# One pool of eight PSUM banks, and work of VectorE moved to ScalarE and GpSimd, in a two-layer fp32 model kernel

## The edit

One choice of bank over all eight replaces the four rings: each step takes the bank that came free first. Normalisations A, C and D are applied by ScalarE as scale and bias; B stays on VectorE. For D the root mean square of the normalised rows is worked out from the variance, so the squares on ScalarE and the rescaling on VectorE go. The quantiser's product with the inverse scale and its rounding subtraction move to GpSimd, and one rounding buffer takes the place of two. The rotary sum and the low part of its split move to GpSimd, the high part to ScalarE; the first mixer's gate product moves to GpSimd too. The last half's squares have a semaphore of their own. ORDER is replaced by another string over the same tracks, in which the weights' quantisation is in five steps instead of one (both strings are left out here).

```diff
-RINGS = dict(score=(0, 1), max=(2, 3), value=(4,), side=(5, 6, 7))
...
+        out["weights",] = [v for n in range(3) for v in [("fp4_quant", n, part) for part in range(QUANT_PARTS)] + [("fp4_turn", n)]] + [("rope_weights",)]
...
-        out += [("stats", "D", b, c), ("norm", "D", b, c), ("rms", b, c), ("rescale", b, c), ("turn", "D", b, c)]
+        out += [("stats", "D", b, c), ("norm", "D", b, c), ("turn", "D", b, c)]
...
-        first = min(n for n, s in enumerate(steps) if s[0] == "max")
-        last = max(n for n, s in enumerate(steps) if s[0] == "weigh")
         free_from, bank = dict.fromkeys(range(8), -1), {}
         for n, s in enumerate(steps):
-            keys, ring, until = self.banks(s)
+            keys, until = self.banks(s)
             for key in keys:
-                bank[key] = min(RINGS[ring] if first <= n <= last or ring != "side" else range(8), key=free_from.get)
+                bank[key] = min(free_from, key=free_from.get)
                 assert free_from[bank[key]] < n or until == s
                 free_from[bank[key]] = at[until]
...
+                mean, variance = mv[b][c][:, :, 0], mv[b][c][:, :, 1]
+                if stage == "D":
+                    both = spread_of[b][c]
+                    nc.gpsimd.tensor_scalar(both[:, 0, :], variance, 1.0, 0.0, ALU.mult, ALU.add)
+                    link(nc.gpsimd.tensor_scalar(both[:, 1, :], variance, LN_EPS, 0.0, ALU.add, ALU.add))
+                    nc.gpsimd.tensor_tensor(both[:], both[:], halves[:], ALU.pow).then_inc(s_roots[b][c], 1)
+                    return
+                if stage == "B":
+                    link(nc.gpsimd.tensor_scalar(veps[b][c][:], variance, LN_EPS, 0.0, ALU.add, ALU.add))
+                    nc.gpsimd.tensor_tensor(rstd[b][c][:], veps[b][c][:], half_neg[:], ALU.pow).then_inc(s_rstd[b][c], 1)
+                    return
+                nc.gpsimd.tensor_scalar(shift[b][c][:], mean, -1.0, 0.0, ALU.mult, ALU.add)
+                link(nc.gpsimd.tensor_scalar(veps[b][c][:], variance, LN_EPS, 0.0, ALU.add, ALU.add))
+                link(nc.gpsimd.tensor_tensor(rstd[b][c][:], veps[b][c][:], half_neg[:], ALU.pow))
+                nc.gpsimd.tensor_tensor(shift[b][c][:], shift[b][c][:], rstd[b][c][:], ALU.mult).then_inc(s_rstd[b][c], 1)
...
             def glu(b, ct):
-                if b == 0:
-                    return
                 pool.wait_ge(s_scan, CT * b + ct + 1)
                 pool.wait_ge(s_sz, 4 * b + 2 * ct + 2)
                 nc.gpsimd.tensor_tensor(drive[:, ct, :], drive[:, ct, :], sz[:, ct, :], ALU.mult).then_inc(s_glu, 1)
...
+            def quant(part, *what):
 
                 src, n, done, _ = quantized(*what)
-                k = n_round[0] % 2
-                n_round[0] += 1
-                pool.wait_ge(s_round, n_round[0])
-                nc.gpsimd.tensor_tensor(blocks(src), blocks(qr[k][:, 0:n]), spread_out(bscale[k], n), ALU.mult).then_inc(done, 1)
-
-            def fp4_quant(n):
-                quant_end("w", n)
+                k = n_quant[0]
+                if part == 1:
+                    pool.wait_ge(s_inverse, k + 1)
+                    if k:
+                        pool.wait_ge(s_round, k)
+                    nc.gpsimd.tensor_tensor(blocks(qa[:, 0:n]), blocks(src), spread_out(binv, n), ALU.mult).then_inc(s_scaled, 1)
+                elif part == QUANT_PARTS - 1:
+                    rounded = qr
+                    pool.wait_ge(s_round, k + 1)
+                    link(nc.gpsimd.tensor_tensor(rounded[:, 0:n], rounded[:, 0:n], qm[:, 0:n], ALU.subtract))
+                    nc.gpsimd.tensor_tensor(blocks(src), blocks(rounded[:, 0:n]), spread_out(bscale[k % 2], n), ALU.mult).then_inc(done, 1)
+                    n_quant[0] += 1
...
+            def rope_split(b, c):
+                h = slice(c * BANK, (c + 1) * BANK)
+                n = 2 * b + c + 1
+                pool.wait_ge(s_rturn, n)
+                nc.gpsimd.tensor_tensor(rsum[:], rsum[:], rot[:], ALU.add).then_inc(s_rsum, 1)
+                pool.wait_ge(s_rhi, n)
+                nc.gpsimd.tensor_tensor(rsplit[b][:, 1, h], rsum[:], rsplit[b][:, 0, h], ALU.subtract).then_inc(s_rope, 1)
...
+            def norm(stage, b, c):
+                if stage == "B":
+                    return
+                act.wait_ge(s_rstd[b][c], seq(stage) + 1)
+                for t in range(TH):
+                    ins = nc.scalar.activation(xn[b][:, c * TH + t, :], x[:, b * TB + c * TH + t, :], ACT.Identity,
+                                               bias=shift[b][c][:, t:t + 1], scale=rstd[b][c][:, t:t + 1])
+                ins.then_inc(s_norm[b][c], 1)
...
+            def rope_split(b, c):
+                act.wait_ge(s_rsum, 2 * b + c + 1)
+                nc.scalar.copy(rsplit[b][:, 0, c * BANK:(c + 1) * BANK], rsum[:]).then_inc(s_rhi, 1)
...
-            def rms_of(b, c):
-                act.wait_ge(s_norm[b][c], seq("D") + 1)
-                for t in range(c * TH, (c + 1) * TH):
-                    ins = nc.scalar.activation(junk[:, t % TH * P:t % TH * P + P], xn[b][:, t, :], ACT.Square,
-                                               accum_out=ssq[:, b * TB + t:b * TB + t + 1])
-                link(ins)
-                act.sem_inc(s_ssq, 1)
...
             def norm(stage, b, c):
-                dve.wait_ge(s_rstd[b][c], seq(stage) + 1)
-                for t in range(TH):
-                    ins = nc.vector.tensor_scalar(xn[b][:, c * TH + t, :], x[:, b * TB + c * TH + t, :], mv[b][c][:, t, 0:1],
-                                                  rstd[b][c][:, t:t + 1], ALU.subtract, ALU.mult)
-                ins.then_inc(s_norm[b][c], 1)
+                if stage == "B":
+                    dve.wait_ge(s_rstd[b][c], seq(stage) + 1)
+                    for t in range(TH):
+                        ins = nc.vector.tensor_scalar(xn[b][:, c * TH + t, :], x[:, b * TB + c * TH + t, :], mv[b][c][:, t, 0:1],
+                                                      rstd[b][c][:, t:t + 1], ALU.subtract, ALU.mult)
+                    ins.then_inc(s_norm[b][c], 1)
+                if stage != "D":
+                    return
+                deviation, inverse = spread_of[b][c][:, 0, :], spread_of[b][c][:, 1, :]
+                factor = rstd[b][c]
+                dve.wait_ge(s_roots[b][c], 1)
+                link(nc.vector.tensor_tensor(rms[:], deviation, inverse, ALU.mult))
+                link(nc.vector.tensor_scalar(rms[:], rms[:], RMS_EPS, None, ALU.add))
+                link(nc.vector.reciprocal(rinv[:], rms[:]))
+                link(nc.vector.tensor_tensor(factor[:], rinv[:], inverse, ALU.mult))
+                nc.vector.scalar_tensor_tensor(out=shift[b][c][:], in0=mv[b][c][:, :, 0], scalar=-1.0, in1=factor[:],
+                                               op0=ALU.mult, op1=ALU.mult).then_inc(s_rstd[b][c], 1)
...
                 src, n, done, count = quantized(*what)
+                k = n_quant[0]
+                scale, grid = bscale[k % 2], qm[:, 0:n]
+                small = (slice(None), slice(0, n // BLOCK))
                 if part == 0:
                     quant_ends.append((done, count))
-                k = len(quant_ends) - 1
-                scale, rounded = bscale[k % 2], qr[k % 2]
-                small = (slice(None), slice(0, n // BLOCK))
-                if part:
-                    dve.wait_ge(s_own["dve"], quant_count[-1])
-                elif k >= 2:
-                    dve.wait_ge(*quant_ends[k - 2])
-                if part == 0:
-
+                    if k >= 2:
+                        dve.wait_ge(*quant_ends[k - 2])
+                    if k:
+                        dve.wait_ge(s_scaled, k)
                     link(nc.vector.tensor_reduce(bmax[small], blocks(src), AX, ALU.max, apply_absolute_value=True))
                     link(nc.vector.tensor_scalar(scale[small], bmax[small], 1.0 / 6.0, 1e-12, ALU.mult, ALU.max))
-                    ins = nc.vector.reciprocal(binv[small], scale[small])
-                elif part == 1:
-                    ins = nc.vector.tensor_tensor(blocks(qa[:, 0:n]), blocks(src), spread_out(binv, n), ALU.mult)
+                    nc.vector.reciprocal(binv[small], scale[small]).then_inc(s_inverse, 1)
                 elif part == 2:
-
-                    link(nc.vector.tensor_scalar(qm[:, 0:n].bitcast(I32), qa[:, 0:n].bitcast(I32), EXPONENT, None, ALU.bitwise_and))
-                    ins = nc.vector.tensor_scalar(qm[:, 0:n], qm[:, 0:n], 1.0, ROUND, ALU.max, ALU.mult)
+                    dve.wait_ge(s_scaled, k + 1)
+                    if k:
+                        dve.wait_ge(*quant_ends[k - 1])
+                    link(nc.vector.tensor_scalar(grid.bitcast(I32), qa[:, 0:n].bitcast(I32), EXPONENT, None, ALU.bitwise_and))
+                    nc.vector.tensor_scalar(grid, grid, 1.0, ROUND, ALU.max, ALU.mult).then_inc(s_grid, 1)
                 elif part == 3:
```

(76 more changed lines are left out.)

74 lines of the change are left out of this document (26 added, 48 removed).

## The program it belongs to

```python
x = x + _L0_attn_ref(_layernorm(x), ...)   # A: conv, h = g*h + (1-g)*x, y*silu(z) + D*x, projection
x = x + _L0_ffn_ref(_layernorm(x), ...)    # B
x = x + _L1_attn_ref(_layernorm(x), ...)   # C: causal softmax(q k + q_rope k_rope) v, W_o
x = x + _L1_ffn_ref(_layernorm(x), ...)    # D

def fp4_quant_dequant(x):                  # in B, of x, of the weights and of the hidden layer
    xb = x.reshape(shape[:-1] + (shape[-1] // BLOCK, BLOCK))         # BLOCK = 16
    scale = jnp.maximum(jnp.max(jnp.abs(xb), axis=-1, keepdims=True) / 6.0, 1e-12)
    xn = xb / scale
    idx = jnp.searchsorted(_MID, jnp.abs(xn))
    return (_GRID[idx] * jnp.sign(xn) * scale).reshape(shape)

def _ternary_linear(x, w):                 # in D
    alpha = jnp.mean(jnp.abs(w))
    w_t = jnp.sign(w) * (jnp.abs(w) > 0.5 * alpha)
    rms = jnp.sqrt(jnp.sum(x * x, axis=-1, keepdims=True)) / jnp.sqrt(d)
    return jnp.einsum('bsd,fd->bsf', x / (rms + EPS), w_t)
```

## Baseline

| | before |
|---|---|
| time, median of 3 | 543.18 us |
| the profiled execution's own time | 543.68 us |
| its span | 541.9 us |
| TensorE busy (PE) | 435.5 us, 80% |
| VectorE busy (DVE) | 417.9 us, 77% |
| ScalarE busy (ACT) | 268.8 us, 50% |
| GpSimd busy (POOL) | 117.6 us, 22% |
| mean granted TensorE clock | 0.934 |

### Profiler output for the unedited kernel

How to read it: one execution, slowest core, us unless ns; L and a number is a source line. 1 busy time by engine, 2 the same in 40 slices (tenths; PEclk the granted TensorE clock), 3 DMA queues, 4 the chain that set the end, 5 groups by cost and what they waited for, 6 DMA issues and landing times.

```text
span 541.9 us, 7913 instructions
## 1 busy us (share of the span) xinstructions
PE 435.5 (80%) x2653; PEld 209.1 (39%) x2653; DVE 417.9 (77%) x836; ACT 268.8 (50%) x552; POOL 117.6 (22%) x151
## 2 busy tenths in 40 slices
PE   1943156697899779877978999999779899999887
PEld 1513134344344225322433444663233333335265
DVE  6977868878898996999889877788696877373054
ACT  1620012243575514616614667666467366867773
POOL 7910211301211610400311011322110202020131
PEclk9975757888999998899979999999999999999999
DMA  6200000058138210000000470302840000000001
GB/s 160 62 1 0 0 1 0 1 129 195 28 97 195 61 39 2 1 0 1 2 1 0 106 172 2 74 2 70 185 98 1 2 0 2 1 2 21 0 2 59
DMA packets 30343, 24.03 MB, mean 44 GB/s; under 512 B 4832, under 2 KB 30048, under 8 KB 30304
## 3 DMA queue, kind: packets, MB, share of 16 engines
q1 hardware_dynamic: 29792, 23.46, 18.0%
q10 hardware_dynamic: 512, 0.07, 0.1%
HBM read 6.67 MB, written 4.19 MB: 20 GB/s over the span
## 4 chain that ended last, share of the span: by engine, by line
PE 52%; DVE 31%; ACT 6%; issue 5%; POOL 3%; DMA 2%; SPq 1%; ACTq 0%; DVEq 0%; POOLq 0%
PE bank L1056 47%; DVE mx L974 7%; DVE my L974 6%; PE bank L1063 3%; ACT probs L716 3%; DVE xn L809 2%; DVE drive L836 1%; DVE bst L800 1%; DVE qm L882 1%; POOL rstd L536 1%; DVE bscale L875 1%; POOL probs L588 1%; DVE qm L881 1%; PE bank L1145 1%; DVE bmax L874 1%
## 5 line engine op out<-in xcount | busy, mean ns | idle before, releaser
L716 ACT ACTIVATE probs<-bank 128x512 f32<-128x512 f32 (+1 forms) x304 | 162.2, 575 | 80.0 <-PE bank L1056 77.7
L974 DVE TENSOR_REDUCE mx<-bank 128x1 f32<-128x512 f32 (+3 forms) x216 | 134.2, 663 | 31.3 <-PE bank L1056 30.3
L1056 PE MATMUL bank<-Ks,Qs 120*128 120x512 f16 (+3 forms) x384 | 114.3, 338 | 24.7 <-DVE mx L974 12.7
L1056 PE MATMUL bank<-Qs,Ks 121*128 121x512 f16 (+3 forms) x384 | 102.4, 331 | 11.3 <-ACT probs L716 7.9
L588 POOL TENSOR_SCALAR_AFFINE_SELECT probs<-probs 128x512 f32<-128x512 f32 x64 | 45.5, 712 | 173.2 <-ACT probs L716 173.2
L1056 PE MATMUL bank<-probs,vaug 128*32 128x512 f32 (+3 forms) x768 | 81.6, 502 | 1.3 <-POOL probs L588 1.0
L1056 PEld LDWEIGHTS bank<-Ks,Qs 120*128 120x128 f16 x384 | 37.3, 98 | 84.0 <-DVE mx L974 44.1
L1056 PEld LDWEIGHTS bank<-Qs,Ks 121*128 121x128 f16 x384 | 31.8, 98 | 92.0 <-ACT probs L716 72.9
L974 DVE TENSOR_REDUCE my<-bank 128x1 f32<-128x384 f32 (+3 forms) x88 | 52.5, 639 | 3.4 <-PE bank L1056 2.4
L1056 PE MATMUL bank<-mask_qk,identb 128*128 128x128 bf16 x256 | 50.9, 225 | 0.0
L1063 PE MATMUL bank<-ident,xn 128*128 128x128 f32 x80 | 15.3, 322 | 29.7 <-DVE xn L809 15.1
(11 more groups left out here) (160 smaller groups left out, 635.6 us busy)
## 6 DMA issues: line engine op xcount, KB each, us to landing
Qs<-rsplit SPq DMA_DIRECT2D x48, 128.0 KB
Ks<-rsplit SPq DMA_DIRECT2D x48, 128.0 KB
split_scratch<-split SPq DMA_DIRECT2D x24, 128.0 KB, 2.4
Qs<-split_scratch SPq DMA_DIRECT2D x16, 96.0 KB
Ks<-split_scratch SPq DMA_DIRECT2D x16, 96.0 KB
out_dram<-x SPq DMA_DIRECT2D x4, 256.0 KB, 2.3
x<-L_attn_x_dram SPq DMA_DIRECT2D x2, 256.0 KB, 3.2
cossin<-rotary_dram SPq DMA_DIRECT2D x1, 512.0 KB, 3.9
```

What stands on the lines that cost most here:

```text
L716: nc.scalar.activation(probs[k % 2][:, h0:h0 + nh, 0:w], src, ACT.Exp, scale=SCALE).then_inc(s_exp, 1)
L974: nc.vector.tensor_reduce(dst, src, AX, ALU.max).then_inc(s_mx, 1)
L1056: return nc.tensor.matmul(o, l, r, start=start, stop=stop)
```

## Measured

The edit saved 4.5% of the run time.

The changed kernel takes 519.69 us (median of four runs, 519.07 to 520.34) against 543.32 us (median of four, 542.47 to 550.70): a ratio of 0.955, 95% interval 0.951 to 0.959.

What follows compares the result with a forecast made beforehand. VectorE was taken to bound most of the kernel where the change acts. Gains of about 4 us (start), 12 to 14 (attention), 2 or 3 (later attention) and 3 (last layer), together some 24, gave 519 us, range 502 to 535.

Steps and rivals of the forecast that it cites:

- The start: Start of the kernel, where normalisation stands behind GpSimd's constants: about 4 us gained.
- VectorE as the limit in the first half of attention: Attention beside the second sequence's mixer and front: lighter VectorE and freer banks return 12 to 14 of TensorE's 27 idle us.
- The quantiser pays itself back: Quantiser rounds: two operations on GpSimd add about 1 us each round, VectorE's relief only repays it; TensorE's 13.6 us wait stays.
- The last layer's chain: Last layer: the shorter normalisation and rescale chain gives about 3 us.
- Later attention: Attention after the shared stretches, where TensorE was taken to set the pace: 2 or 3 us gained.
- The way to end slower: GpSimd: fifteen longer quantisations in series, causal masks queued behind; without the gains about 560 us; chance of slower 0.07.

## Review

### Why the prediction came out at the time measured, and which of its steps missed

519 us was forecast and 519.69 measured, and that closeness is luck. The terms of the sum add up to 21 to 24 us, of which the upper end was taken. The start missed by some 6 us one way (4 us gained were forecast, 1.8 were lost), the first half of attention by 6 to 8 us the other way (12 to 14 forecast, 19.7 measured). The condition on which the gain hangs, the new order of the steps, was not in the sum.

**The main cause** is that three things gain together: the work moved off VectorE, the new order of the steps, and the pool of banks which that order needs. Measured, with 543.32 us before and 519.69 after:

| time, us | order of before | new order |
|---|---|---|
| rings of banks, work as before | 543.32 | not run |
| pool of eight, work as before | 539.16 | 548.64 |
| rings of banks, work moved | 571.94 | 620.87 |
| pool of eight, work moved | 566.11 | 519.69 |

Under the pool, moving the work costs 27.0 us in the old order (566.11 - 539.16) and gains 28.9 us in the new one (548.64 - 519.69). With the work moved and the new order, the pool is worth 101.2 us (620.87 - 519.69). Of the parts tried alone, the pool gained some 6 us (539.16 beside 545.04) and the moves cost 26.9 (571.94 beside 545.04); the new order alone was not run.

Why the order decides whether the moves gain is shown in part, by the waits. Between the first and the last attention unit TensorE was idle for 51.3 us with the pool alone and 61.1 us with the moves added in the old order, but for 48.0 us with pool and new order and 33.1 us with the moves added there. With the moves in the old order TensorE waited 14.4 us in 14 places for GpSimd's causal masks, the longest of them behind rotary sums on GpSimd and normalisations on ScalarE; in the new order it was 0.7 us in one. VectorE's wait for the quantiser's product fell from 15.7 to 8.4 us, that for the roots of D's variance from 9.5 to 2.4, and ScalarE's wait for the rotary sums from 11.4 to 3.7: in the list of the new order more steps stand between these requests and their use (on average 6.5 in place of 3.4 behind the quantiser's product, 24.0 in place of 2.0 ahead of the rotary sum). It does not hold for ScalarE's normalised rows: they stand closer to their transposition than in the old order (in D 56.2 steps in place of 151.8), and TensorE waited 19.7 us for them in place of 18.0. How the 46.4 us between the two orders divide over the string was not taken apart.

Where the parts act is seen in five of the kernels (one profiled execution each, the second the slowest of ten and the last the fastest of four; stretches between the starts of the product that closes an attention unit):

| stretch, us | to 1st unit | 1st to 9th | 9th to 16th | tail |
|---|---|---|---|---|
| kernel before | 159.4 | 195.5 | 160.7 | 26.4 |
| pool and new order, work as before | 164.4 | 191.0 | 155.0 | 37.9 |
| the same, root mean square from the variance | 162.9 | 191.0 | 149.1 | 33.0 |
| changed kernel | 161.2 | 175.8 | 147.8 | 32.7 |
| changed kernel with the old order | 163.9 | 206.2 | 163.0 | 26.6 |

**VectorE as the limit in the first half of attention: right under the new order, and a little small.** 12 to 14 us were forecast from a lighter VectorE and freer banks; the stretch from the first to the ninth attention unit shortened by 19.7 us. Pool and new order made 4.5 us of it and the moves 15.2, with VectorE busy 13.8 us less in it (165.1 to 151.3). Put back alone, the quantiser's two operations lengthened it by 6.2 us, the normalisations by 5.1, the rotary sums with the gate product by 2.8. Over the span VectorE was spared 50.7 us (417.9 to 367.2), as estimated. But the prediction took the sparing as the gain by itself: under the pool with the old order the same moves made this stretch longer, 206.2 us in place of 199.0, and with the old order and rings they made the kernel 4.8% slower.

**The quantiser pays itself back: right in the sum.** With product and subtraction back on VectorE the kernel took 520.34 us, the same within the noise, though VectorE had 17.8 us more to do; GpSimd's two operations are 0.5 to 0.7 us longer each than VectorE's. It is no tie at every place: with them back the first half of attention was 6.2 us longer, the start 1.9 and the second half 3.6 shorter. TensorE's wait for the quantised activations stayed near its size, as forecast (13.6 us, then 11.4).

**The start: wrong.** About 4 us were forecast there, from normalisations that leave VectorE; the first attention unit closes 1.8 us later. What was put at nothing is the price of the new order: with pool and new order but the work as before, this unit closed at 164.4 us, 5.0 later than in the kernel before (with the pool alone it was 155.3). The moves took 3.2 us of that back, about what was forecast. They would have taken more, but the first mixer's gate product went to GpSimd on the chain: the mixer's last matmuls began at 49.95 us against 49.60 before, and at 46.22 us when the rotary sums and this product were put back on VectorE, where the first unit closed at 159.0. Why the new order costs the start was not taken apart.

**The last layer's chain: mis-sized.** The root mean square from the variance was priced at about 3 us. With all other work back on VectorE it was worth 11.9 us: 548.64 us with the old chain, 536.72 us with the root mean square from the variance. In the profiled executions 4.9 us of this lie in the tail and 5.9 in the second half of attention, beside which this layer already runs; the 1.5 us at the start, where the chain does not run, show how far two executions differ. Its old chain (squares on ScalarE, root on GpSimd, rescaling on VectorE) hardly loads an engine, but with it TensorE waited 7.6 us for the rescaled rows. The size holds for the place that the run gave the chain in the new order, squares right behind the normalisation and rescaling right ahead of the transposition; another place was not tried.

**Later attention: wrong in its reason.** 2 or 3 us were expected, since TensorE was taken to set the pace. From the ninth to the sixteenth unit 12.8 us went: 5.6 with pool and new order, 5.9 with the root mean square from the variance, 1.3 with the other moves. Then 6.3 us came back in the tail, which the new order makes longer (26.6 us with the old one). TensorE's busy time was no floor: it fell by 21.6 us over the span for the same matmuls, as they overlapped more. Net this is 6.5 us against the 5 or 6 forecast for later attention and last layer, by offsetting misses.

**The way to end slower: the size came, under a condition left unsaid, and only half of the mechanism.** Fifteen longer rounds of the quantiser, with masks queued behind them, were to give about 560 us. The new sharing with the old order and the pool gave 566.11 us. VectorE did wait for the quantiser there, 15.7 us for its product; the masks' longest waits, however, lay behind rotary sums and normalisations, and at none of the fourteen did GpSimd come from an operation of the quantiser. In the new order both waits shrank.

One point remains open: normalisations, quantiser, rotary sums and gate product are worth 17.0 us together against 8.0 us one by one. In the first half of attention they add up (14.1 us one by one, 15.2 together). The difference lies in the second half, which each of them, put back alone, made 1.8 to 3.6 us shorter, and all together 1.3 us longer; why is not shown.

### What to carry to other kernels

Where engines run fixed lists in order, moving work to an idle but slower engine is priced by the wait between request and use as well as by the busy time it spares: decide the move and the order of the steps together, and test each with and without the other. Ask also what will stand behind the moved work in the list of the engine that takes it (here the masks). Sharing of PSUM banks belongs to the same decision, since a string of steps that a pool allows may be ruinous under rings. Before moving an operation off a busy engine, look whether it stands on the chain there (the first gate product did); a chain that hardly loads an engine, as the root mean square's, may be worth more than a load. And when a forecast comes out to a fraction of a per cent, compare it stretch by stretch before trusting its terms.

### What the runs showed of the hardware

TensorE's busy time is not a constant of the work: 411 to 425 us in all eight kernels with the pool and 435 to 468 us in the three with rings, for the same 2653 matmuls, while the mean granted clock of the changed kernel (0.921) was no higher than before (0.934).

VectorE and GpSimd held each other up where both read SBUF: the one that started second took longer. VectorE's update of the mixer (two SBUF inputs, 128 x 1024) and GpSimd's gate product overlapped in the changed kernel; each view gives count, then min/median/max ns, then first and last start:

```profile
L873 DVE SCALAR_TENSOR_TENSOR xc<-xc,dpar,drive x4: 1273/2159/3344, 45.4 to 209.1; 128x1024 f32<-128x1024 f32 x4
```

```profile
L563 POOL TENSOR_TENSOR drive<-drive,sz x4: 2335/3300/4256, 41.1 to 205.8; 128x1024 f32<-128x1024 f32 x4
```

In the first mixer the second gate product started at 45.28 us and took 2.33 us, about its shortest, while the update, started at 45.35, took 3344 ns against 1273 at its fastest. The first gate product, in turn, started at 41.08 us beside a scan of VectorE that had started at 40.92: the scan took its usual 2.27 us and the product 4.24. The Trainium skill, page "SBUF — State Buffer", section "Who interferes with whom", says that a VectorE instruction with two SBUF inputs contends with a GpSimd instruction that reads SBUF; the rows agree, with 2.07 us added to one instruction of 1.27.

GpSimd's power of a 128 x 4 tile took 1.01 to 1.11 us and of a 128 x 8 tile 1.67 us on average in the changed kernel, so the size of even so small a tile counts there.
